# Routed expert blocks of 128 rows with one owner, and TensorE reading expert weights by register address

### What is the reference?

```python
t = x.reshape(-1, 256)
scores = softmax(t @ gate_w.T)
weights, indices = top_k(scores, 2)              # 2 of 16 experts for each token
y = zeros_like(t)
for e in range(16):                              # INTER = 176
    w_e = sum(where(indices == e, weights, 0.0), axis=-1)
    y = y + _swiglu(t, w1[e], w3[e], w2[e]) * w_e[:, None]
z = _swiglu(t, sw1, sw3, sw2)                    # shared expert
return y + z
# _swiglu(t, wa, wb, wo) = (silu(t @ wa.T) * (t @ wb.T)) @ wo.T
```

### Which lines change?

A piece now has 128 rows, so a block is one piece with one owner, and the worst case takes 31 blocks. The weight copies, their buffers and semaphores are gone. TensorE loads the owners into registers (6 before the first block, 10 at each of the two passes of its loop, 11 after it) and its matmuls read the weights of all experts at an address made from the register. The second part of the down weights is read with its 48 rows only, so that the zeros below them need not be set. The output buffers and their store semaphores become four in place of two. The loop covers blocks 5 to 20 (two passes of eight).

```diff
-PARTS = 2
-ROWS = P // PARTS
-BLOCKS = -(-((2 * N + EXPERTS * (ROWS - 1)) // ROWS) // PARTS)
-PIECES = BLOCKS * PARTS
+ROWS = P
+BLOCKS = (2 * N + EXPERTS * (ROWS - 1)) // ROWS
...
-    def zero_rows(pool):
-        nc.gpsimd.memset(w2_sb[:, :, 1, :], 0.0).then_inc(w2_zero, 1)
-
-    def load_rest(sp):
-        sp.wait_ge(w2_zero, 1)
         sp.dma_start(w2_sb[0:R2, :, 1, :], w2b).then_inc(w_in, 16)
...
-    y_b = [sb(f"y_b{i}", [P, E]) for i in range(2)]
+    y_b = [sb(f"y_b{i}", [P, E]) for i in range(4)]
...
-    b_stored = [sem(f"b_stored{i}") for i in range(2)]
+    b_stored = [sem(f"b_stored{i}") for i in range(4)]
...
             def step(b, c):
-                if not (isinstance(b, int) and b + 2 >= BLOCKS):
-                    first_weights(b + 2, (c + 2) % 4)
                 silu(b + 1, (c + 1) % 4)
...
             def step(b, c):
-                weights(b + 2, (c + 2) % 4)
                 hid(b + 1, (c + 1) % 4)
...
+            owner_regs = [pe.alloc_register(f"{tag}_owner{i}") for i in range(12)]
+
+            def owners(b, n):
+
+                where = owner_i[0:1, b:b + n] if isinstance(b, int) else owner_i[0:1, ds(b, n)]
+                pe.load(owner_regs[0:n], where)
+                return [pe.snap(r, min_val=0, max_val=EXPERTS - 1) for r in owner_regs[0:n]]
+
+            def up(b, c, e):
                 c %= 2
-                pe.wait_ge(first_w13, b + 1)
-                pe.wait_ge(second_w13, b + 1)
                 pe.wait_ge(b_xt_out, b + 1)
                 after(pe, b_hid, b - 1)
                 for k in range(NE):
-                    for q in range(PARTS):
-                        part = slice(q * ROWS, (q + 1) * ROWS)
-                        last = nc.tensor.matmul(u_ps[c][part, 0:2 * INTER], xt[c][:, k, part], w13_b[c][:, q, k, :],
-                                                start=k == 0, stop=k == NE - 1, skip_group_check=True)
+                    last = nc.tensor.matmul(u_ps[c][:, 0:2 * INTER], xt[c][:, k, :],
+                                            w13_sb[:, ds(e, 1), k, :].rearrange("p a c -> p (a c)"),
+                                            start=k == 0, stop=k == NE - 1)
                 last.then_inc(b_up, 1)
...
+            def down(b, c, e):
                 c %= 2
-                pe.wait_ge(both_w2, PARTS * (b + 1) if isinstance(b, int) else b * PARTS + PARTS)
                 pe.wait_ge(b_ht_out, b + 1)
                 after(pe, b_y_out, b - 1)
-                for k in range(2):
-                    for q in range(PARTS):
-                        part = slice(q * ROWS, (q + 1) * ROWS)
-                        last = nc.tensor.matmul(y_ps[c][part, 0:E], ht_b[c][:, k, part], w2_b[c][:, q, k, :],
-                                                start=k == 0, stop=k == 1, skip_group_check=True)
+                for k, r in ((0, P), (1, R2)):
+                    last = nc.tensor.matmul(y_ps[c][:, 0:E], ht_b[c][0:r, k, :],
+                                            w2_sb[0:r, ds(e, 1), k, :].rearrange("p a c -> p (a c)"),
+                                            start=k == 0, stop=k == 1)
                 last.then_inc(b_y, 1)
...
+            def ahead(i):
+                place[0] = 0
+                know(i * 8 + 4, 10)
...
+            with pe.Fori(0, EIGHTS) as i:
+                ahead(i)
+                for k in range(5, 13):
+                    step(i * 8 + k, k % 4)
```

More of the change, by code:

```diff
@@ L882, in mixture @@
     w2_sb = sb("w2_sb", [P, EXPERTS, 2, E])
-    w_in, w2_zero = sem("w_in"), sem("w2_zero")
+    w_in = sem("w_in")
     R2 = INTER - P
@@ L891, in load_weights @@
         sp.dma_start(w2_sb[:, :, 0, :], w2a).then_inc(w_in, 16)
-    def zero_rows(pool):
-        nc.gpsimd.memset(w2_sb[:, :, 1, :], 0.0).then_inc(w2_zero, 1)
-    def load_rest(sp):
-        sp.wait_ge(w2_zero, 1)
         sp.dma_start(w2_sb[0:R2, :, 1, :], w2b).then_inc(w_in, 16)
     if front is not None:
-        front(load_weights, zero_rows, load_rest)
+        front(load_weights)
     rows_sb = [rows0, sb("rows1", [P, NT, W])]
@@ L915, in mixture @@
     scan = [sb(f"scan{i}", [P, 2 * EXPERTS]) for i in range(3)]
-    count_b = m.xnt[0:1, :, :].rearrange("o k n -> o (k n)")[:, 0:PIECES * EXPERTS]\
+    count_b = m.xnt[0:1, :, :].rearrange("o k n -> o (k n)")[:, 0:BLOCKS * EXPERTS]\
         .rearrange("o (b e) -> o b e", e=EXPERTS)
[L918 to L924, removed]
+    owner, owner_i = sb("owner", [1, BLOCKS]), sb("owner_i", [1, BLOCKS], I32)
     xg = [sb(f"xg{i}", [P, W]) for i in range(4)]
@@ L955, in mixture @@
     b_ht, b_ht_out, b_y, b_y_out = sem("b_ht"), sem("b_ht_out"), sem("b_y"), sem("b_y_out")
-    first_w13, second_w13, both_w2 = sem("first_w13"), sem("second_w13"), sem("both_w2")
-    b_stored = [sem(f"b_stored{i}") for i in range(2)]
+    b_stored = [sem(f"b_stored{i}") for i in range(4)]
     a_mm, b_mm, silu_out, h_out, h_t = sem("a_mm"), sem("b_mm"), sem("silu_out"), sem("h_out"), sem("h_t")
@@ L976, in bc, with stored_before @@
         return ap.unsqueeze(2).broadcast_to(G)
+    EIGHTS = (BLOCKS - 9) // 8
     def steps_of_blocks(eng, step):
[L980 to L984, removed]
+        for b in range(1, 5):
+            step(b, b % 4)
+        with eng.Fori(0, EIGHTS) as i:
+            for k in range(5, 13):
                 step(i * 8 + k, k % 4)
-        for b in range(3 + 8 * eights, BLOCKS - 2):
+        for b in range(5 + 8 * EIGHTS, BLOCKS - 2):
             step(b, b % 4)
+    def stored_before(b, c):
+        return 16 * (b // 4) if isinstance(b, int) else (b - c) * 4
     with nc.Block() as block:
@@ L997, in _ @@
                 load_weights(sp)
-                load_rest(sp)
             sp.wait_ge(scattered, 16 * 2 * NT)
@@ L1012, in _ @@
             steps_of_blocks(sp, step)
-            sp.wait_ge(b_stored[0], 16 * ((BLOCKS + 1) // 2))
-            sp.wait_ge(b_stored[1], 16 * (BLOCKS // 2))
+            for c, done in enumerate(b_stored):
+                sp.wait_ge(done, 16 * len(range(c, BLOCKS, 4)))
             for h in range(NT // 2):
@@ L1027, in _ @@
         def _(pool):
-            if front is None:
-                zero_rows(pool)
             for i in range(2):
@@ L1034, in _ @@
                 nc.gpsimd.memset(scan[i][:, 0:EXPERTS], 0.0)
-            nc.gpsimd.memset(owner_i[:, :, :], 0).then_inc(consts, 1)
+            nc.gpsimd.memset(owner_i[:, :], 0).then_inc(consts, 1)
             for i in range(2):
@@ L1056, in send @@
                 nc.gpsimd.indirect_dma_start(m.ys, bass.IndirectOffsetOnAxis(ap=dest_b[c][:, :], axis=0),
-                                             y_b[c % 2][:, :], None).then_inc(b_stored[c % 2], 16)
+                                             y_b[c][:, :], None).then_inc(b_stored[c], 16)
             send(0, 0)
@@ L1109, in y_of @@
             def y_of(b, c):
-                c %= 2
                 act.wait_ge(b_y, b + 1)
-                if not (isinstance(b, int) and b < 2):
+                if not (isinstance(b, int) and b < 4):
                     act.wait_ge(b_stored[c], stored_before(b, c))
[L1114 to L1136, removed]
+                nc.scalar.activation(y_b[c][:, :], y_ps[c % 2][:, 0:E], ACT.Copy).then_inc(b_y_out, 1)
             xt_out(0, 0)
@@ L1139, in _ @@
             silu(0, 0)
-            first_weights(2, 2)
             xt_out(2, 0)
@@ L1155, in _ @@
             step(b, b % 4)
-            y_of(b, b % 2)
-            y_of(b + 1, (b + 1) % 2)
+            y_of(b, b % 4)
+            y_of(b + 1, (b + 1) % 4)
             if "scalar" in more:
                 more["scalar"](act)
-            act.wait_ge(b_stored[0], 16 * ((BLOCKS + 1) // 2))
-            act.wait_ge(b_stored[1], 16 * (BLOCKS // 2))
+            for c, done in enumerate(b_stored):
+                act.wait_ge(done, 16 * len(range(c, BLOCKS, 4)))
             for h in range(NT // 2):
@@ L1210, in set_owners @@
             def set_owners():
-                each = [1, PIECES, EXPERTS]
+                each = [1, BLOCKS, EXPERTS]
                 chain(V.tensor_tensor(count_b[:, :, :], ends[0:1, :].unsqueeze(1).broadcast_to(each),
                                       m.pieces[:, :].unsqueeze(2).broadcast_to(each), ALU.is_le))
[L1215 to L1218, removed]
+                chain(V.tensor_reduce(owner[:, :], count_b[:, :, :], AX.X, ALU.add))
+                V.tensor_scalar(owner_i[:, :], owner[:, :], float(EXPERTS - 1), None, ALU.min).then_inc(owners_set, 1)
             def set_weights():
@@ L1280, in dest_of @@
                 if not (isinstance(b, int) and b < 4):
-                    dve.wait_ge(b_stored[c % 2], 16 * (b // 2 - 1) if isinstance(b, int) else (b - c % 2) * 8 - 16)
+                    dve.wait_ge(b_stored[c], stored_before(b, c))
                 V.tensor_copy(dest_b[c][:, :], xg[c][:, E:E + 1].bitcast(I32)).then_inc(b_dest, 1)
[L1285 to L1311, removed]
             hid(0, 0)
@@ L1325, in _ @@
             step(BLOCKS - 2, (BLOCKS - 2) % 4)
```

(66 more changed lines are left out.)

### Where does the old version spend its time?

One profiled execution on the slowest core, in us unless ns is written; L12 is line 12 of the kernel. 1 busy time (PEld: TensorE's weight loads), 2 busy tenths in 40 slices (PEclk: granted clock), 3 DMA queues, 4 the chain that ended last, 5 costly groups with the idle time before them and its releaser, 6 DMA issues. The chain is left out here.

```text
span 1181.5 us, 23055 instructions
## 1 busy us (share of the span) xinstructions
PE 1081.3 (92%) x7552; PEld 895.3 (76%) x7552; DVE 829.7 (70%) x1871; ACT 642.1 (54%) x1196; POOL 388.6 (33%) x418
## 2 busy tenths in 40 slices
PE   4799999999999999999999997899677889778995
PEld 4699999999999999999999997745463334378553
DVE  5578778778777877877887876577548675255772
ACT  2466556556656656655565654456222567634661
POOL 3434224323413413422331403463232133515231
PEclk9899999999999999999999997999887899969998
DMA  7910000000000000000000003822335300082224
GB/s 209 182 36 14 2 14 15 0 13 13 13 0 13 13 0 13 13 0 13 0 0 1 1 1 147 272 82 90 98 78 101 61 3 3 17 279 90 82 89 134
DMA packets 39636, 65.19 MB, mean 55 GB/s; under 512 B 7254, under 2 KB 30646, under 8 KB 38422
## 3 DMA queue, kind: packets, MB, share of 16 engines
q1 hardware_dynamic: 31510, 50.60, 16.3%
q0 software_dynamic: 5376, 11.17, 2.9%
q10 hardware_dynamic: 2688, 2.62, 0.7%
HBM read 39.95 MB, written 17.87 MB: 49 GB/s over the span
## 5 line engine op out<-in xcount | busy, mean ns | idle before, releaser
L553 ACT ACTIVATE a_pt_hi<-a_t_ps 128x512 fp32r<-128x512 f32 x256 | 139.4, 596 | 107.7 <-PE a_t_ps L779 107.3
L638 DVE TENSOR_REDUCE a_neg_max<-a_s_ps 128x1 f32<-128x1024 f32 x128 | 156.1, 1219 | 37.5 <-PE a_s_ps L272 37.2
L646 DVE TENSOR_TENSOR a_pt_lo<-a_t_ps,a_pt_hi 128x512 fp32r<-128x512 f32 x256 | 164.1, 682 | 8.0 <-ACT a_pt_hi L553 1.0
L441 POOL TENSOR_TENSOR a_rrms<-a_msq,a_minus_half 128x8 f32<-128x8 f32 x32 | 52.5, 1640 | 333.9 <-DVE a_msq L622 333.9
L615 DVE CUSTOM_DVE_ANT_0 a_junk<-a_qkv 128x128 f32<-128x128 f32 x256 | 99.1, 387 | 79.6 <-ACT a_qkv L517 73.6
L270 PE MATMUL a_pv_ps<-a_pt_hi,a_v_hi 128*128 128x256 f32 x512 | 154.4, 302 | 0.0
L541 ACT ACTIVATE a_probs<-a_s_ps,a_neg_max 128x1024 f32<-128x1024 f32 x128 | 143.6, 1122 | 4.1 <-DVE a_neg_max L638 4.1
L517 ACT ACTIVATE a_qkv<-a_mm_ps 128x384 f32<-128x384 f32 x124 | 61.0, 492 | 154.4 <-PE a_mm_ps L272 154.4
L272 PE MATMUL a_pv_ps<-a_pt_hi,a_v_lo 128*128 128x256 f32 x512 | 144.3, 282 | 0.0
L271 PE MATMUL a_pv_ps<-a_pt_lo,a_v_hi 128*128 128x256 f32 x512 | 144.0, 281 | 0.0
L779 PE MATMUL a_t_ps<-m_ident,a_probs 128*128 128x128 f32 x1024 | 132.9, 272 | 0.1
(11 more groups left out here) (314 smaller groups left out, 2451.0 us busy)
## 6 DMA issues: line engine op xcount, KB each, us to landing
moe_w_sb<-in_w SPq DMA_DIRECT2D x8, 1408.0 KB, 11.4
sorted_rows_moe<-m_xnt SPq DMA_DIRECT2D x8, 771.0 KB
moe_xg<-sorted_rows_moe SPq DMA_DIRECT2D x48, 128.5 KB, 2.1
a_w_raw<-in_w_qkv SPq DMA_DIRECT2D x16, 384.0 KB, 3.1
moe_w_sb<-in_w2a SPq DMA_DIRECT2D x2, 2048.0 KB, 22.7
a_wo_raw<-in_w_o SPq DMA_DIRECT2D x1, 2048.0 KB
m_rows<-results SPq DMA_DIRECT2D x8, 256.0 KB, 5.3
moe_rows<-results ACTq DMA_DIRECT2D x8, 256.0 KB, 6.0
```

Of the source, the lines that this page charges most:

```text
L441: nc.gpsimd.tensor_tensor(rrms[:, tiles, :].rearrange("p t c -> p (t c)"), msq[:, tiles, :].rearrange("p t c -> p (t c)"), minus_half[:, : ...
L553: nc.scalar.activation(pt_hi[J % 2][:, 4 * a:4 * a + 4, (t % 2) * P:(t % 2 + 1) * P], t_ps[a][:, :, :], ACT.Copy).then_inc(p_hi_out, 1)
L638: nc.vector.tensor_reduce(neg_max[:, q:q + 1], s_ps[q][:, :], AX.X, ALU.max, negate=True).then_inc(s_max, 1)
L646: nc.vector.tensor_tensor(pt_lo[t // 2 % 2][where], t_ps[a][:, :, :], f32(pt_hi[t // 2 % 2][where]), ALU.subtract).then_inc(p_lo_out, 1)
```

### How long did it take before?

| | |
|---|---|
| median of 3 runs | 1185.27 us (1184.37 to 1185.64) |
| the profiled execution's own time; its span | 1183.25 us; 1181.5 us |
| granted TensorE clock, mean | 0.954 |
| busy: PE, PEld, DVE, ACT, POOL | 92%, 76%, 70%, 54%, 33% |
| routed blocks of the first mixture | from about 762.6 to 836 us |
| routed blocks of the second mixture | from about 1092.3 to 1161 us |

### What happened to the run time?

The kernel now needs 4.7% more time.

The changed kernel takes 1241.37 us (median of 4, 1239.04 to 1242.93) against 1185.45 us for the kernel before on the same chip: 1.0467 times as long, with a 95% interval of 1.0443 to 1.0491. That is 56 us slower.

The account below looks back on a forecast made before the run. TensorE was taken to bound the routed blocks of both mixtures. The sum was 1185 + 39 (more blocks) - 3 (output buffers) + 4 (register loads) = 1225 us, range 1212 to 1240, with chance 0.95 of slower.

Parts of the forecast that it names:

- 64-column halves had already run side by side: Down projection of a routed block: eight 64-column passes take 0.86 us together, the same as four full passes of 0.215.
- Seven blocks more in each mixture, 39 us in all: Routed blocks of both mixtures: 31 blocks, not 24, add 7 x 2.78 = 19.5 us in each mixture.
- A block stays at 2.65 to 2.80 us: TensorE's work for a routed block: four full down passes 0.86 us, up projection 1.18 against 1.33, block time as before.
- Weight copies beside the chain, nothing given back: Steady routed blocks: the removed VectorE and ScalarE copies lie beside TensorE's chain of waits, so they give nothing back.
- Four output buffers give back 3 us in the first mixture: First mixture: the output copy's 4.7 us wait for a store goes away, some 3 us of TensorE's time.
- Register loads, 4 us in all: TensorE loads owners into registers three times in a mixture, about 0.7 us each, adding 4 us in all.
- Not slower, at 1157 us, if full passes ran as fast as halves follow each other: Rival for routed blocks: a block takes about 1.7 us, 31 of them 53 against 67; chances faster 0.03, same 0.02.

### Why the prediction failed on the size

The forecast was 1225 us, 1212 to 1240, slower: the direction was right, and 1241.37 us is 16 us over it and just outside its range.

The main cause of the outcome is the one that it named. TensorE sets the pace of the routed blocks, a block costs it about as much with one piece as with two, and there are 31 blocks in place of 24. With the changed kernel going through 24 blocks only, it took 1195.48 us, 45.9 us less; with 31 blocks in the kernel before, otherwise unchanged but for one small VectorE instruction, it took 1229.43 us, 44.5 us more than before. That 64-column halves had already run side by side holds as well: four full passes of 256 columns take 0.86 us where they keep 128 rows, as the eight halves did.

The 16 us are spread over several terms. As an estimate from the numbers below: some 3 us for blocks of 2.83 us where the sum took 2.78 (62 blocks); some 5 for two long steps in the first mixture, which grew by 2.4 us where 3 were to be given back; 2 for the register loads; and 2 to 6 for the middle attention, which the sum left out. These overlap a little, since a register load falls into the two long steps.

Point by point:

- *Seven blocks more in each mixture, 39 us in all.* Right: seven blocks are 19.8 us of the 24.1 by which the second mixture's stage grew.
- *A block stays at 2.65 to 2.80 us.* This step failed. It took the down projection for four full passes of 0.215 us each, but two of them no longer have 128 rows: the change reads the second part of the down weights with its 48 rows, and going from 128 rows to 48 and back stops TensorE's weight loads for 0.33 us each time. The four passes took 1.06 us for 0.86, and the transpose behind them 0.37 us for 0.22. With the zeros and the 128 rows put back, a block takes 2.485 us in place of 2.83, and the kernel 1222.50 us, 18.9 us less. That the block of 2.83 us came out so near the forecast is luck: two errors nearly cancelled. The step left out the 0.35 us of the 48 rows, and it kept 0.29 us that belonged to the 64-column weights: the transpose took 0.37 us and the up projection 1.33 before, and they take 0.22 and 1.19 where every matmul of a block has full-size weights. In the trace of before the weight loads stop for 0.38 us ahead of that transpose and for 0.17 us ahead of the up projection; no run changes the columns alone. The Trainium skill, in "TensorEngine Tiling (Array Packing)", section Key Properties, states that changing the tiling mode, and not just the tile, drains TensorE. The traces fit that, with 0.35 us less a block when the rows stay at 128, but they don't show which mode 48 rows select.
- *Weight copies beside the chain, nothing given back.* This fits: VectorE's busy share falls from 70 to 63%, and the chain of a steady block holds only TensorE's groups before and after. No run takes the copies away alone.
- *Four output buffers give back 3 us in the first mixture.* Wrong. In the kernel before, ScalarE waited for a store with its output copy, and VectorE waited for the same stores before it took the next rows' destinations, of which there were four buffers already. After the change ScalarE doesn't wait and VectorE does, up to 3.4 us at a time, for GpSimd still issues its first store only at 778.6 us, behind its preparation of the next attention's weights. TensorE's longest wait there is 1.97 us where it was 2.35, so the buffers gave back 0.4 us of it. The two long steps there, from one up projection to the next, are 6.19 and 4.94 us in place of 5.36 and 3.35, with the clock at its lower level behind the wait; with fixed experts, so without a register load at that place, there is one long step of 5.3 us and the clock stays at 1.00. Windows after (stretch, us, busy of PE, PEld, DVE, ACT, POOL, clock, DMA share, GB/s):

```profile
780.00:784.00 4.00, 2.17 (x5) 1.01 (x6) 0.93 (x4) 0.31 (x2) 1.88 (x2) 0.78 0.39 135
784.00:789.50 5.50, 5.50 (x15) 3.25 (x15) 0.83 (x3) 1.16 (x4) 0.95 (x1) 0.54 0.13 47
789.50:800.00 10.50, 10.50 (x46) 6.48 (x45) 3.14 (x11) 4.03 (x12) 3.82 (x4) 1.00 0.28 89
```

- *Register loads, 4 us in all.* The mechanism is right, the size a little low: with fixed experts in place of the owners, and so no register loads, the kernel took 1235.15 us, 6.2 us less. One load takes 0.84 to 1.56 us; the two steps around the turn of the loop, and around its end, take 0.80 to 0.87 us more. The first load of the second mixture lengthens an idle time of TensorE from 0.56 to 1.64 us, behind which the clock is low.
- *Not in the sum at all:* the middle attention, whose code didn't change, took 172.6 and 174.8 us in two profiles against 168.4 and 170.3, with the clock at its lower level once more at one place. That is 2 to 6 us. This fall of the clock comes behind a longer wait of TensorE, which ends when a small transfer has landed; why that lands later is open.
- *Not slower, at 1157 us, if full passes ran as fast as halves follow each other:* they don't; a full pass of 256 columns starts every 0.215 us in both kernels.

### What carries over to other kernels?

When an engine bounds a loop, count its passes for all blocks of the worst case: taking copies off other engines bought nothing that shows here, and larger pieces cost seven blocks more in each mixture. Before matmuls are given fewer rows or columns of weights, look in the trace for gaps in the weight loads where the shape changes: reading 48 rows in place of 128 with zeros looked like less work and cost 18.9 us, while 96 rows among 128, in the shared expert, left no gap. Before a wait is taken out of a sum, look for a second wait on the same event by another engine; here it took over.

### What did the runs show of the hardware?

- Going from 128 to 48 rows of weights and back costs TensorE 0.35 us a pair of changes (a block of 2.83 against 2.485 us), with gaps of 0.33 us in the weight loads at both. Going from 128 rows to 96, in the shared expert's fp32r matmuls, left no gap.
- A matmul that reads its moving operand (the one that streams past the held weights) at a register's address is no slower than one at a fixed address: 2.83 us a block with both. Loading 6 to 11 registers from SBUF takes TensorE's sequencer 0.84 to 1.56 us.
- An idle time of 1.64 us in place of 0.56 us ahead of the second mixture's blocks was followed by a mean granted clock of 0.61 for 4 us, where it had been 1.00. So it went in all eight profiles: 1.62 to 1.65 us of idle time and a clock of 0.59 to 0.67 in the four with register loads, 0.56 us and 1.00 in the four without.
